# Attention and a mixture of experts on eight cores: constant products at the start, other banks, another order around the keys

**Trace summary.** How to read it: one execution, slowest core, us unless ns; L and a number is a source line. 1 busy time by engine, 2 the same in 40 slices (tenths; PEclk the granted TensorE clock), 3 DMA queues, 4 the chain that set the end, 5 groups by cost and what they waited for, 6 DMA issues and landing times.

```text
span 52.6 us, 790 instructions; the slowest of 8 cores (51.9 to 52.7 us)
## 1 busy us (share of the span) xinstructions
PE 44.8 (85%) x235; PEld 36.5 (69%) x235; DVE 30.4 (58%) x105; ACT 31.4 (60%) x68; POOL 36.0 (68%) x49
## 2 busy tenths in 40 slices
PE   2999699999998956599999789999999999997000
PEld 2999466998758845499965368787788787885000
DVE  3639505567045346737963996049574878958820
ACT  4500790492046497791499999999999998000000
POOL 1900079999999999999992000929999986786700
PEclk9999999999999999755999999999999999999999
DMA  0497999984000000000000002553999100000022
GB/s 0 174 242 98 308 287 305 361 299 181 6 0 12 0 0 0 0 0 0 0 6 0 13 0 92 76 171 132 354 377 349 44 0 12 0 0 0 6 97 103
DMA packets 2501, 5.40 MB, mean 103 GB/s; under 512 B 288, under 2 KB 960, under 8 KB 2240
## 3 DMA queue, kind: packets, MB, share of 16 engines
q1 hardware_dynamic: 2496, 5.34, 32.4%
HBM read 5.06 MB, written 0.28 MB: 102 GB/s over the span
## 4 chain that ended last, share of the span: by engine, by line
PE 68%; DVE 10%; DMA 8%; issue 2%; SPq 2%; POOL 1%; ACT 1%; DVEq 1%
PE bank L751 8%; DMA wk_sb<-wkT 8%; PE bank L755 7%; PE bank L752 7%; PE bank L788 6%; PE bank L785 6%; PE bank L784 6%; PE bank L675 4%; PE bank L668 4%; PE bank L719 2%; DVE hidden_lo L582 2%; PE bank L662 2%; DVE weighted_y L589 2%; PE bank L714 2%; PE bank L636 2%
## 5 line engine op out<-in xcount | busy, mean ns | idle before, releaser
L421 ACT ACTIVATE hidden_hi<-bank,smalls_sb 128x512 fp32r<-128x512 f32 x16 | 12.3, 771 | 1.9 <-PE bank L755 1.9
L283 POOL TENSOR_TENSOR w_lo<-w_sb,w_hi 128x512 fp32r<-128x512 f32 x8 | 10.2, 1271 | 0.6
L582 DVE TENSOR_TENSOR hidden_lo<-bank,hidden_hi 128x512 fp32r<-128x512 f32 x12 | 8.0, 682 | 3.3 <-ACT bank L423 3.2
L751 PE MATMUL bank<-xn_hi,w_hi 128*128 128x512 f32 (+1 forms) x20 | 8.7, 433 | 1.1 <-ACT xn_hi L412 0.6
L307 POOL TENSOR_TENSOR hidden_lo<-hidden,hidden_hi 128x512 fp32r<-128x512 f32 x4 | 5.2, 1296 | 6.1 <-ACT hidden L423 6.1
L423 ACT ACTIVATE bank<-bank,smalls_sb 128x512 f32<-128x512 f32 x12 | 8.8, 736 | 0.0
L313 POOL TENSOR_TENSOR acc<-acc,weighted_y 128x512 f32<-128x512 f32 x6 | 7.8, 1292 | 1.0 <-DVE weighted_y L589 0.8
L589 DVE SCALAR_TENSOR_TENSOR weighted_y<-bank,smalls_sb,combine_all 128x512 f32<-128x512 f32 (+1 forms) x9 | 6.2, 690 | 2.6 <-DMA combine_all<-combine_dram 1.5
L752 PE MATMUL bank<-xn_hi,w_lo 128*128 128x512 f32 (+1 forms) x20 | 7.5, 377 | 0.0
L755 PE MATMUL bank<-xn_lo,w_hi 128*128 128x512 f32 (+1 forms) x20 | 7.4, 378 | 0.0
L785 PE MATMUL bank<-hidden_hi,w_lo 128*128 128x512 f32 (+1 forms) x18 | 6.6, 369 | 0.0
(11 more groups left out here) (118 smaller groups left out, 79.0 us busy)
## 6 DMA issues: line engine op xcount, KB each, us to landing
combine_all<-combine_dram SPq DMA_DIRECT2D x8, 256.0 KB, 7.5
w_sb<-w1T SPq DMA_DIRECT2D x1, 1024.0 KB, 7.9
w_sb<-w2T SPq DMA_DIRECT2D x1, 1024.0 KB, 10.1
x_sb<-x_tok SPq DMA_DIRECT2D x2, 256.0 KB, 3.0
out<-acc SPq DMA_DIRECT2D x2, 128.0 KB, 1.8
w_attn_sb<-w_attn SPq DMA_DIRECT2D x1, 192.0 KB, 4.5
smalls_sb<-smalls SPq DMA_DIRECT2D x1, 80.0 KB, 4.3
wk_sb<-wkT SPq DMA_DIRECT2D x1, 64.5 KB, 4.4
```

Source lines behind the costliest of these rows:

```text
L283: g.tensor_tensor(lo[:, part(n)], whole[:, part(n)], hi[:, part(n)].bitcast(F32), ALU.subtract)\
L421: A.activation(hidden_hi[:, i, c, :], h, ACT.Gelu, bias=bias).then_inc(s["hi_done"], 1)
L582: V.tensor_tensor(hidden_lo[:, i, c, :], h_ps[i % 3][c][:, :], hidden_hi[:, i, c, :].bitcast(F32), ALU.subtract)\
L751: T.matmul(dst, w1_hi[:, chunk(i, c)], xn2_hi[:, t], start=True, stop=False)
```

**Timings so far.**

- time, median of 3 runs: 54.46 us (53.85 to 54.61)
- profiled execution: its own time: 54.41 us
- its span, slowest core (core 3): 52.7 us
- spans of the eight cores: 51.9 to 52.7 us
- mean granted clock, cores 3 and 7 / the others: 0.968, 0.967 / 0.992 to 0.997
- own tokens landed, first statistics of them: 3.93 us from the start
- busy share PE / DVE / ACT / POOL: 85% / 58% / 60% / 68%
- chain that ended last: PE / DVE / DMA: 68% / 10% / 8%

**Reference program.**

```python
x = x + attention(layernorm(x))   # 16 heads of 8; x is (4, 1024, 128)
    # q, k, v = x @ wq.T, x @ wk.T, x @ wv.T;  qf, kf = elu(q) + 1, elu(k) + 1
    # denom = sum(qf * sum_s(kf)) + 1e-6;  kv = kf.T @ v;  out = (qf @ kv / denom) @ wo.T + bo
x = x + moe(layernorm(x))         # 8 experts, hidden 256, the best 2 by router logits
    # combine = softmax of the top 2 logits;  y_e = gelu(x @ w1[e].T + b1[e]) @ w2[e].T + b2[e]
    # out = sum_e combine[:, e] * y_e
```

**Modification.** Four of the six `ones_first` products move ahead of the dummies, and the other two behind the first keys; they use 128 rows of 1/128 and of 1 in place of one row of ones. Six dummies are left of ten. Scales are spread into the bank and columns from which the tokens were just copied, and the weight products and queries get other banks. The product of `wk` comes behind the transposes of the other tokens; `wqvc` and `cr` behind all keys; `woc_router` behind the second half of the queries. ScalarE computes the other tokens' scales before it copies them, and copies `wqvc` and `cr` behind all exponentials of the keys; VectorE copies `woc_router` behind `kvT_heads`.

```diff
@@ -42,7 +42,7 @@
     AHEAD = 3
     COMBINE_AT = 2
     W_PARTS = 4
-    WARM = 10
+    WARM = 6
 
     LO_ON_POOL = [(2, 1), (3, 1), (4, 1), (5, 1)]
     WX = P + E
@@ -72,7 +72,8 @@
         center_router = sb("center_router", [P, WX])
         ones = sb("ones", [P, P])
         one = sb("one", [P, 1])
-        one_row = sb("one_row", [1, HW], BF16)
+        unit = sb("unit", [P, 1], BF16)
+        share = sb("share", [P, 1], BF16)
         den_eps = sb("den_eps", [P, 1])
         head_mask = sb("head_mask", [P, P])
         rank = sb("rank", [P, OWN, E])
@@ -138,12 +139,12 @@
         wqc, wvc = wqvc[:, 0:D], wqvc[:, D:2 * D]
 
 
-        wkc_ps, wqvc_ps, cr_ps = bank[5][:, 0:D], bank[5][:, D:3 * D], bank[5][:, 3 * D:3 * D + E]
-        xT_ps = [bank[b][:, 0:2 * P] for b in (3, 6, 1, 0)]
-        rstd_ps = [bank[b][:, 2 * P:4 * P] for b in (3, 6, 1, 0)]
+        wkc_ps, wqvc_ps, cr_ps = bank[1][:, 2 * P:3 * P], bank[0][:, 2 * P:4 * P], bank[0][:, 0:E]
+        xT_ps = [bank[b][:, 0:2 * P] for b in (6, 1, 0, 5)]
+        rstd_ps = xT_ps
         k_ps = [bank[b][:, 0:2 * D] for b in (4, 7, 2, 3)]
-        q_ps, woc_ps = [bank[b][:, 0:2 * P] for b in (5, 2)], bank[6][:, 0:WX]
-        knT_ps, ksum_ps, kvT_ps = bank[1][:, 0:D], bank[0][:, 0:D], bank[3][:, 3 * P:3 * P + D]
+        q_ps, woc_ps = [bank[b][:, 0:2 * P] for b in (6, 1)], bank[3][:, 0:WX]
+        knT_ps, ksum_ps, kvT_ps = bank[5][:, 0:D], bank[0][:, 0:D], bank[2][:, 2 * P:2 * P + D]
         den_ps = [bank[4][:, 0:2 * P], bank[7][:, 0:2 * P]]
         w_x1_ps, w_x1T_ps = bank[1][:, D:D + WX], bank[1][:, 3 * P:3 * P + D]
         x1_ps, x1T_ps = [bank[b][:, 0:WX] for b in (5, 0, 6, 3)], bank[4]
@@ -157,7 +158,7 @@
         y_ps = [bank[b] for b in (4, 7, 4, 7, 4, 7, 6, 3, 1)]
 
         NAMES = """x_own_in x_other_in wk_in w_attn_in small_in w1_in w2_in
-            one_set filled row_set consts_set center_set ident_set masks_once masks_set
+            unit_set one_set filled consts_set center_set ident_set masks_once masks_set
             wkc_ps_done wkc_done wqvc_ps_done wqvc_done cr_ps_done cr_done woc_ps_done woc_done
             stats_done moments_done log_done rstd1_done mean_scaled_done shift_done x_hat_done
             xT_ps_done xT_done rstd_ps_done xsT_done k_ps_done exp_k_done kf_done q_ps_done exp_q_done qf_done x_boT_done
@@ -355,17 +356,17 @@
             scales(0)
             act.wait_ge(s["wkc_ps_done"], 1)
             A.activation(wkc[:, :], wkc_ps, ACT.Copy).then_inc(s["wkc_done"], 1)
+            scales(1)
             token_columns(2)
             token_columns(3)
-            scales(1)
             exp_keys(0)
-            act.wait_ge(s["cr_ps_done"], 1)
-            A.activation(center_router[:, D:WX], cr_ps, ACT.Copy).then_inc(s["cr_done"], 1)
             exp_keys(1)
-            act.wait_ge(s["wqvc_ps_done"], 1)
-            A.activation(wqvc[:, :], wqvc_ps, ACT.Copy).then_inc(s["wqvc_done"], 1)
             exp_keys(2)
             exp_keys(3)
+            act.wait_ge(s["wqvc_ps_done"], 1)
+            act.wait_ge(s["cr_ps_done"], 1)
+            A.activation(wqvc[:, :], wqvc_ps, ACT.Copy).then_inc(s["wqvc_done"], 1)
+            A.activation(center_router[:, D:WX], cr_ps, ACT.Copy).then_inc(s["cr_done"], 1)
 
             def exp_queries(h):
                 act.wait_ge(s["q_ps_done"], h + 1)
@@ -433,11 +434,12 @@
         def _(dve):
             V = nc.vector
 
+            V.memset(share[:, :], 1.0 / P)
+            V.memset(unit[:, :], 1.0).then_inc(s["unit_set"], 1)
             V.memset(one[:, :], 1.0).then_inc(s["one_set"], 1)
             V.memset(center, -1.0 / D).then_inc(s["filled"], 1)
             V.memset(ident[:, :], 0.0).then_inc(s["filled"], 1)
             V.memset(head_mask[:, :], 1.0).then_inc(s["filled"], 1)
-            V.memset(one_row[:, :], 1.0).then_inc(s["row_set"], 1)
             V.memset(ln_eps[:, :], LN_EPS)
             V.memset(minus_one[:, :], -1.0)
             V.memset(ones[:, :], 1.0)
@@ -476,9 +478,6 @@
             key_features(1)
             key_features(2)
             key_features(3)
-            dve.wait_ge(s["woc_ps_done"], 1)
-            V.tensor_copy(woc_router[:, :], woc_ps).then_inc(s["woc_done"], 1)
-
             def query_features(h):
                 dve.wait_ge(s["exp_q_done"], h + 1)
                 t = cols(2 * h, 2)
@@ -491,6 +490,8 @@
             query_features(1)
             dve.wait_ge(s["kvT_ps_done"], 1)
             V.tensor_tensor(kvT_heads[:, :], kvT_ps, head_mask[:, :], ALU.mult).then_inc(s["kvT_done"], 1)
+            dve.wait_ge(s["woc_ps_done"], 1)
+            V.tensor_copy(woc_router[:, :], woc_ps).then_inc(s["woc_done"], 1)
 
             def scaled_queries(h):
                 dve.wait_ge(s["rden_done"], h + 1)
@@ -633,8 +634,11 @@
                     T.matmul(spare[:, 0:P], one[:, :].broadcast_to([P, P]), one[:, :].broadcast_to([P, P]), start=True, stop=True)
 
             def ones_first(dst):
-                T.matmul(dst, one_row[:, 0:P], one_row[:, 0:dst.shape[1]], start=True, stop=False)
-
+                T.matmul(dst, share[:, :].broadcast_to([P, P]), unit[:, :].broadcast_to([P, dst.shape[1]]), start=True, stop=False)
+
+            pe.wait_ge(s["unit_set"], 1)
+            for n in range(4):
+                ones_first(k_ps[n])
             pe.wait_ge(s["one_set"], 1)
             keep_busy(WARM, bank[1])
             pe.wait_ge(s["ident_set"], 1)
@@ -646,16 +650,13 @@
 
             token_columns(0)
             token_columns(1)
-            pe.wait_ge(s["wk_in"], 16)
-            pe.wait_ge(s["center_set"], 1)
-            T.matmul(wkc_ps, center, wk_sb[:, 0:D], start=True, stop=True).then_inc(s["wkc_ps_done"], 1)
             pe.wait_ge(s["x_other_in"], 16)
             token_columns(2)
             token_columns(3)
-            pe.wait_ge(s["row_set"], 1)
-            ones_first(k_ps[0])
-            ones_first(k_ps[1])
-            ones_first(k_ps[2])
+            pe.wait_ge(s["wk_in"], 16)
+            pe.wait_ge(s["center_set"], 1)
+            pe.wait_ge(s["xT_done"], 2)
+            T.matmul(wkc_ps, center, wk_sb[:, 0:D], start=True, stop=True).then_inc(s["wkc_ps_done"], 1)
 
             def spread_scales(n):
                 for j in range(2 * n, 2 * n + 2):
@@ -674,37 +675,35 @@
                 for j in range(2 * n, 2 * n + 2):
                     T.matmul(knT_ps, x_hat[:, j, :], kf[:, j, :], start=(j == 0), stop=(j == TILES - 1)).then_inc(s["knT_ps_done"], 1)
 
-            pe.wait_ge(s["xT_done"], 2)
             pe.wait_ge(s["rstd1_done"], 1)
             spread_scales(0)
+            pe.wait_ge(s["wkc_done"], 1)
             spread_scales(1)
-            pe.wait_ge(s["wkc_done"], 1)
+            keys(0)
+            ones_first(q_ps[0])
+            pe.wait_ge(s["xsT_done"], 2)
+            ones_first(q_ps[1])
+            pe.wait_ge(s["rstd1_done"], 2)
+            pe.wait_ge(s["xT_done"], 3)
+            spread_scales(2)
+            pe.wait_ge(s["xT_done"], 4)
+            spread_scales(3)
+            keys(1)
+            keys(2)
+            keys(3)
             pe.wait_ge(s["w_attn_in"], 16)
             T.matmul(wqvc_ps, center, w_attn_sb[:, 0:2 * D], start=True, stop=True).then_inc(s["wqvc_ps_done"], 1)
-            keys(0)
-            ones_first(k_ps[3])
-            pe.wait_ge(s["xT_done"], 4)
-            pe.wait_ge(s["rstd1_done"], 2)
-            spread_scales(2)
-            spread_scales(3)
             pe.wait_ge(s["small_in"], 16)
             T.matmul(cr_ps, center, smalls_sb[:, ROUTER:ROUTER + E], start=True, stop=True).then_inc(s["cr_ps_done"], 1)
-            keys(1)
-            pe.wait_ge(s["cr_done"], 1)
-            T.matmul(woc_ps, wo_sb, center_router[:, :], start=True, stop=True).then_inc(s["woc_ps_done"], 1)
-            keys(2)
-            keys(3)
             key_input_sum(0)
-            pe.wait_ge(s["wqvc_done"], 1)
-            ones_first(q_ps[0])
             key_input_sum(1)
             key_input_sum(2)
-            ones_first(q_ps[1])
             key_input_sum(3)
 
             def queries(h):
                 T.matmul(q_ps[h], wqc, xsT[:, cols(2 * h, 2)], start=False, stop=True).then_inc(s["q_ps_done"], 1)
 
+            pe.wait_ge(s["wqvc_done"], 1)
             queries(0)
 
             def residual(j):
@@ -722,6 +721,8 @@
             T.matmul(ksum_ps, knT[:, :], ones[:, :], start=True, stop=True).then_inc(s["ksum_done"], 1)
             T.matmul(kvT_ps, wvc, knT[:, :], start=True, stop=True).then_inc(s["kvT_ps_done"], 1)
             queries(1)
+            pe.wait_ge(s["cr_done"], 1)
+            T.matmul(woc_ps, wo_sb, center_router[:, :], start=True, stop=True).then_inc(s["woc_ps_done"], 1)
             pe.wait_ge(s["ksum_heads_done"], 1)
             pe.wait_ge(s["qf_done"], 1)
             denominators(0)
```

**Estimate beforehand.** From wkT's landing to attention's end TensorE was taken to bound the kernel: 1.06 + 0.44 + 0.23 = 1.73 us off, some 0.4 of new waits against, unsized gains for. Sums end 1.9 us earlier; forecast 52.6 us, range 51.7 to 53.8.

**After the run.** Faster: a run takes 3.5% less time than it did.

The changed kernel took 53.22 us (median of 5 runs, 52.36 to 53.91) against 54.46 us (53.85 to 54.61, 5 runs). The ratio is 0.965, 95% interval 0.958 to 0.972: faster. It compares undisturbed runs alone, the two at 52.36 and 52.47 us against all five of before, so it is lower than the ratio of the two medians, 0.977, and that of the two lowest times, 0.972. The profiled execution took 53.22 us with a span of 51.4 us.

What follows compares the result with a forecast made beforehand.

Steps and rivals of the forecast that it cites:

- The constant products leave TensorE's path and are worth their length there, 1.06 us: Behind wkT's landing: three together 0.43 us, three single 0.21 each; four replace dummies before the tokens, two fall into waits.
- woc_router is worth its 0.23 us, wq and wv's product nothing: Attention on TensorE: woc_router moves to a wait before the denominators, 0.23 us; wq and wv's product only moves before the sums.
- The own tokens come 0.9 us sooner, and the others' transposes, 0.44 us, go ahead of wkT: Kernel start: constant products and six dummies end near 4.4 us, so own tokens come sooner; other transposes leave the path.
- The new waits cost 0.4 us: TensorE waits for scaled tokens before the first keys and for ScalarE's copies of the other tokens, some 0.4 us lost.
- The key sums end near 12.5 us, 1.9 us earlier: End of the key sums on TensorE, where the queries had started at 14.41 us: near 12.5 us, 1.9 earlier.
- waits and slower pieces inside the old sequence: TensorE's old sequence up to the end of the key sums: counted as a further gain, without a size.
- Nothing behind it is tight: After the key sums: weights are split well before they are used, so everything later moves along.
- The strongest way to the other side: TensorE's clock falls in the new gaps, 54.8 us: Gaps between 5.7 and 8.3 us: half speed partly doubles keys and sums, about 5 us; 54.8 us; slower overall 0.07.

**Why the prediction was right, and which of its sizes was not.**

The main cause of the measured gain is the constant products, and about seven tenths of it are their operands, not their place. The stretch is the time on TensorE from the start of wk's product to the start of the first query product, at its shortest over the cores. With the six constant products put back in full it grew from 6.47 to 7.97 us, of the 8.04 it had before the change; put back in their old places but with the new operands it was 6.86. In the old kernel, the new operands alone brought the stretch from 8.04 to 6.96 us and the time to 0.979 of what it was (0.969 to 0.989).

**The constant products leave TensorE's path and are worth their length there, 1.06 us.** Right in direction, wrong in size and in reason: they were worth 1.5 us. And not all six leave. The two of the queries, which were to fall into waits and so cost nothing, stand in the chain of the changed kernel with 0.22 us, with work of TensorE directly behind them; the 1.5 us is what is left after that. The three single ones were priced at the 0.21 us that their pieces of the chain of waits show. But a piece ends where the next instruction starts, and the time lost ahead of the product is booked to the instruction before it. The eight key sums with two such products took 2.60 us from first start to the start of what follows, without them 1.87 in the changed kernel: 0.365 us each, of which 0.21 stand in its own piece. Like for like, two such products among the sums took 2.60 us with one row and 2.00 with 128 in the old order, and 2.68 and 2.08 in the new: 0.30 us each in both. A product of one row did not have its weights loaded while the product before it ran, and neither did the product behind it: load and product started together at 12.07 us, where with 128 rows the load started 0.11 us ahead. Products of 64 and of 32 rows cost as much as those of one: with one of each the sums took 2.60 us again. The Trainium skill, "TensorEngine Tiling (Array Packing)", section Key Properties, says that changing the tiling mode drains TensorE, and its section Available Configurations has modes of 128, 64 and 32 rows. The traces agree so far: 64 and 32 rows between neighbours of 128 both lost the overlap. Whether TensorE drains there, or only cannot load weights ahead, they do not tell apart. The prediction had the new operands in the diff and priced only the move.

**woc_router is worth its 0.23 us, wq and wv's product nothing.** Held: with the three weight products put back, the stretch was 0.25 us longer, and ScalarE's copies among the exponentials showed no cost. Some 0.06 us of it belong to the two constant products of the queries, which had to stand among the sums there.

**The own tokens come 0.9 us sooner, and the others' transposes, 0.44 us, go ahead of wkT.** The first half happened: the transposes started near 4.4 us, where on six of the eight cores they had started at 5.40 (the prediction's 5.31 for the end of the dummies is an estimate that no row shows). The path didn't feel it: wk's product started at 6.24 us in the mean before and at 6.27 after. The prediction took it that wkT, the transfer of wk's weights, alone sets this start. It did on four of the eight cores before and on five after, and it landed 0.3 us later in the execution after the change; on the other cores TensorE's transposes set it. Those, now eight in a row, ran at half rate on several cores, 1.91 us for what takes 1.03 at the full one. On the core where wkT landed first, at 5.4 us, wk's product did start at 5.56. Four dummies had to go all the same: with ten of them in the changed kernel wk's product started 0.8 us later.

**The new waits cost 0.4 us.** Somewhat too low. The products were worth 1.5 us and woc 0.25, together 1.75, of which 1.57 are seen; so with the 0.44 us of transposes out of the stretch, about 0.6 us are left for the new waits. That sum is worked out of single undos, which need not add up exactly. The order of wk's product and the transposes was not tried by itself. But the timeline shows nearly the same size, 0.53 us: TensorE spread the first scales at 6.28 us on one core and began the keys at 7.25, with 0.44 us of work between. Only one of its two parts was foreseen. TensorE waited for the scaled tokens before the first keys, and ahead of that for ScalarE's copy of wk's product, which the prediction does not name; the waits for ScalarE's copies of the other tokens, which it does name, did not come, as behind the first keys TensorE runs on:

```profile
6.28 0.96 PE L663 MATMUL bank<-ident,rstd 128*128 128x128 f32 x4
6.80 0.19 PEld L663 LDWEIGHTS bank<-ident,rstd 128*128 128x128 f32 x2 [0.39 <-ACT wkc L358]
7.25 0.52 PEld L669 LDWEIGHTS bank<-wkc,xsT 128*128 128x128 f32 x4 [0.25 <-DVE xsT L463]
7.25 0.71 PE L669 MATMUL bank<-wkc,xsT 128*128 128x128 f32 x4
7.80 0.38 PE L637 MATMUL bank<-unit,share 128*128 128x256 bf16 x2
8.02 0.60 PE L663 MATMUL bank<-ident,rstd 128*128 128x128 f32 x4
```

**The key sums end near 12.5 us, 1.9 us earlier.** The queries behind them started at 12.84 us in the mean of the cores, against 14.41: 1.57 us. The terms with a size, 1.73 less 0.4, gave only 1.33 us; the 0.57 between that and 1.9 were "waits and slower pieces inside the old sequence", which had no size of their own. The constant products were priced too low by 0.4 us, and that cost lay in just those pieces. So the forecast came within 0.3 us in part by luck: its largest missing term was covered by one without a source.

**Nothing behind it is tight.** Held: from the first query product to the first product of the experts both kernels take 7.7 us on every core.

**The strongest way to the other side: TensorE's clock falls in the new gaps, 54.8 us.** It did not happen in the profiled execution, and it is real. In the kernel with the constant products' places put back, wkT landed late on one core. TensorE had done nothing for 2.05 us, and the granted clock was half, the lower level of 1.2 GHz, from 7.5 us to beyond 13. Windows of that core (us, PE busy, clock, DMA share, GB/s):

```profile
5.60:7.50 1.90, 0.00 (x0) 0.99 0.84 216
7.50:8.00 0.50, 0.41 (x2) 0.50 1.05 350
...
12.00:13.00 1.00, 1.00 (x7) 0.50 0.96 369
13.00:15.00 2.00, 2.00 (x13) 0.68 0.12 49
```

The stretch was 9.57 us there against 6.86 on the other cores, 2.7 us more, and that core's span 54.7 us against 49.9 to 51.7. So the price of 2.2 us in the prediction was of the right order and low: 2.7 us in the stretch alone, and that execution took 56.39 us where the other three of this kernel took 53.07 to 54.14. Part of that difference is the late wkT itself. What it takes was not found out; in the changed kernel one core waited 1.34 us for wkT without a fall. The Trainium skill, "TensorE: Matmul & The Clock Gate", section Part 1: The HAM clock gate, has the rule that a TensorE that has been idle long enough goes back to 1.2 GHz. Of these two waits the longer was followed by the fall and the shorter was not, which agrees with it in direction.

**52.6 us, 51.7 to 53.8.** Measured 53.22 as the median of five: within the range, 0.6 us above its centre. The gain is 1.24 us between the medians and 1.49 between the lowest times, near the 1.57 us of the stretch. The ratio of 0.965 times 54.46 is 52.6, but it sets the two lowest of the five runs against all five of before. Its 0.3 us beyond the stretch are within its interval, and less than what a core loses (1.0 us) when its clock falls to half for some 3 us at the experts' first products, which no core had in the two lowest runs and two cores had in the profiled execution before.

**What to carry to other kernels.**

Give a small helper product on TensorE the same number of rows as its neighbours, for example 1/128 times 1 over 128 rows in place of 1 times 1 over one: between full products it cost 0.30 us less here, about a quarter of what it had cost (0.105 us against 0.405 in one order of the kernel). Price an instruction by the distance between the starts of its neighbours with and without it, not by its own piece of the chain. When a stretch is fed by one transfer, take out of it what doesn't need that transfer; what starts earlier in front of it gained nothing in the mean of the cores here.

**What the runs showed of the hardware that was not expected.**

- A bf16 product of 256 columns with 1, 32 or 64 rows between f32 products of 128 rows costs 0.37 to 0.41 us in the two orders of the kernel; with 128 rows it is 0.07 to 0.11, 0.30 less in each. Their own durations in the profile are 0.28 and 0.27 us and don't show it.
- The weight load of such a product starts with the product, not 0.11 us ahead of it, and so it is with the load and product behind it.
- At the start of the kernel the view by windows gives a granted clock of 1.00 while the passes of the dummies lie 0.21 us apart, twice what the same shape takes later. There the distance of the passes tells the rate, and the column of the clock doesn't.
- The fall to half clock between 20.6 and 26 us comes, in the eight profiled executions, on one or two of the eight cores and costs 1.0 us where it comes, in each of the kernels; what sets it off on one core and not on its neighbour was not found.
